# Two cross-attention layers on one core: the first layer's attend run in seven smaller steps instead of five, and other places for the steps around it

## The chip, the core and the metric

The kernel runs on one core of a Trainium2 chip. It uses TensorE (matrix products, PE in the profile), VectorE (DVE), ScalarE (ACT), GpSimd (POOL) and SyncE (SP), which starts transfers. Each engine has its own queue of instructions and works through it in order; engines wait for each other by semaphores. The metric is the device time of one execution in microseconds.

## The reference, cut to what matters

```python
def _L0(hidden, enc, Wq, Wk, Wv, Wo, bo):            # 20 heads of 16, keys: 64 context rows
    q, k, v = heads(hidden @ Wq), heads(enc @ Wk), heads(enc @ Wv)
    probs = softmax(q @ k.T / sqrt(16))
    return merge(probs @ v) @ Wo + bo + hidden
def _L1(hidden, enc, Wq, Wk, Wv, Wq_ca, Wk_ca, Wv_ca, Wout, b_out):   # 8 heads of 40, T = 4 tokens
    enc, ca = enc[:, :60], enc[:, 60:]
    hs = mha(hidden @ Wq, enc @ Wk, enc @ Wv)
    ca_q1 = einsum('btc,th->bch', ca, Wq_ca)[:, indices]    # a row per channel, spread to 1024 rows
    ca_hs1 = mha(ca_q1, hidden, hidden)
    ca_hs2 = mha(ca_hs1 @ Wq, ca @ Wk_ca, ca @ Wv_ca)
    return (hs + ca_hs2) @ Wout + b_out + hidden
x = _L0(x, ctx_768, ...); x = _L1(x, ctx_768, ...)    # x: 4 batches x 1024 rows x 320, ctx_768: 4 x 64 x 192
```

## The kernel before

A prologue projects the context to keys and values and leaves them in HBM. Then both layers run on features by rows, half a batch (512 rows, `s` = 0 or 1) at a time. Products in the narrow float type keep their accuracy by a split: ScalarE casts a tile to its high part (XH, q0H, X1H, q1H) and another engine subtracts to get the low part (XL, q0L, X1L, q1L).

The steps of the first layer, for a half: `split0` (ScalarE casts XH from the input X, GpSimd subtracts: XL, then the low rows of XH), `project0` (three tiles of eight matmuls; in tile 0 the fifth waits for the low parts, semaphore `x_lo`), `maxima0` (scores for the row maxima, reduced by VectorE), `shift0` (the maxima transposed), `attend0`, `normalize0`, `split_o0`, `output0` (three tiles). `attend0` has ten score tiles ("sT", a pair of heads each; four matmuls for pairs 0 to 7, three for 8 and 9), whose exponentials ScalarE writes into P0, and three value steps ("pv", with the row sums). P0 has four slots, so the exponential of score 4 waits until value step 0 has used the first four, and that of score 8 waits for value step 1. `ATTEND0` says how these are cut into steps.

The second layer has its own `split1`, `project1`, `maxima1`, `scores1`, `values1`, `normalize1`, `output1`, and the attention of channels over rows: `naturals` (x transposed into X1N), `channel_maxima` (12 parts of two matmuls of GS by CAS, each reduced by VectorE), `channel_values` (12 groups), `channel_end`. Then come the token steps: `tokens`, `tokens_back`, `token_scores`, `token_softmax` (an exponential on ScalarE, e, and small VectorE operations up to P3), `spread`, and `final` (twice), which adds the token part to x1T; VectorE's addition lets SyncE write the result.

The order is written out by hand: `PRELUDE` once, then `STEADY` in a loop of three turns, in which the first layer of batch b+1 stands among the steps of the second layer of batch b, then what is left of the last batch. Each engine's queue is this one list, cut to the steps in which that engine has a part. A place in the list is thus a place in every queue.

The first layer uses three banks of PSUM in rotation, the second three others (`Ring`): a product into a bank waits until the product three places earlier in its ring has been read. The order of each ring follows from the step tables.

The keys of the next batch's second layer are loaded by `load1`, on SyncE's queue (five transfers), which waits until the second `final` has been read; `blocks1` on GpSimd builds KB1H, KB1L and CAS from them, and `maxima1` of the next batch waits for all of it.

```python
def load1(b):
    R1.wait_before(sp, b, 0)                      # the last product of the batch before, the second final, is read
    sp.dma_start(KT1[:], keys_of(b, 1)).then_inc(pack1_here, 16)      # and four more
def blocks1(b):
    pool.wait_ge(pack1_here, b * 80 + 80)
def maxima1(b, s, qt):
    if qt == 0:
        pe.wait_ge(q1_hi, (b * 2 + s) * 3 + 3)
        pe.wait_ge(pack1_here, b * 80 + 80)
        pe.wait_ge(blocks1_ready, b * 7 + 7)
```

Of the kernel before, what the change touches and what calls it, by code (L numbers as in the profile page):

```python
# [69 lines left out]
class Ring:  # L70
# [42 lines left out]
    def wait_before(self, eng, b, s, *name):  # L113
# [3 lines left out]
        else:  # L117
# [1 line left out]

ATTEND0 = ([("sT", 0), ("sT", 1), ("sT", 2), ("sT", 3)], [("sT", 4), ("sT", 5), ("pv", 0)],
           [("sT", 6), ("sT", 7)], [("sT", 8), ("sT", 9), ("pv", 1)], [("pv", 2)])


def ring0_order():
    for s in range(2):
# [4 lines left out]
        yield ("maxT", s)  # L132
        yield from ((what, s, i) for part in ATTEND0 for what, i in part)
        yield from (("rec", s, t) for t in range(3))
# [3 lines left out]
def ring1_order():  # L138
    for s in range(2):
# [5 lines left out]
        for name, _, *which in STEADY:  # L145
# [31 lines left out]
PRELUDE = [("load0", 0), ("split0", 0, 0), ("blocks0", 0), ("project0", 0, 0, 0), ("project0", 0, 0, 1),  # L177
# [7 lines left out]
           ("maxima0", 0, 1, 3), ("naturals", 0, 0, 0), ("naturals", 0, 0, 1), ("naturals", 0, 0, 2),  # L185
# [7 lines left out]
STEADY = [("handover", 0, 1), ("load_x", 1, 0), ("load0", 1), ("blocks0", 1), ("project1", 0, 1, 0),  # L193
          ("project1", 0, 1, 1), ("split0", 1, 0), ("project1", 0, 1, 2), ("naturals", 0, 1, 0),
          ("naturals", 0, 1, 1), ("naturals", 0, 1, 2), ("naturals", 0, 1, 3), ("maxima1", 0, 1, 0), ("load_x", 1, 1),
# [7 lines left out]
          ("channel_maxima", 0, 5), ("channel_maxima", 0, 6), ("channel_maxima", 0, 7), ("attend0", 1, 0, 2),  # L203
          ("channel_maxima", 0, 8), ("channel_maxima", 0, 9), ("attend0", 1, 0, 3), ("channel_maxima", 0, 10),
          ("channel_maxima", 0, 11), ("split0", 1, 1), ("attend0", 1, 0, 4), ("channel_shift", 0),
          ("reciprocals0", 1, 0), ("normalize0", 1, 0), ("channel_values", 0, 0), ("split_o0", 1, 0), ("channel_values", 0, 1), ("channel_values", 0, 2), ("output0", 1, 0, 0),
          ("output0", 1, 0, 1), ("channel_values", 0, 3), ("channel_values", 0, 4),
          ("output0", 1, 0, 2), ("project0", 1, 1, 0), ("channel_values", 0, 5), ("split1", 1, 0),
          ("project0", 1, 1, 1), ("channel_values", 0, 6), ("channel_values", 0, 7), ("project0", 1, 1, 2), ("maxima0", 1, 1, 0), ("channel_values", 0, 8),
          ("channel_values", 0, 9), ("maxima0", 1, 1, 1), ("channel_values", 0, 10),  # L210
          ("channel_values", 0, 11), ("channel_end", 0), ("tokens", 0), ("tokens_back", 0), ("maxima0", 1, 1, 2),
          ("maxima0", 1, 1, 3), ("token_scores", 0), ("shift0", 1, 1), ("token_softmax", 0), ("attend0", 1, 1, 0),
          ("spread", 0), ("final", 0, 0), ("attend0", 1, 1, 1), ("final", 0, 1), ("project1", 1, 0, 0),
# [204 lines left out]
def layers(nc, a, scr, w, early, early_here, x_here, out):  # L418

    with ExitStack() as ctx:  # L420
# [212 lines left out]
        def _(act):  # L633
# [18 lines left out]
            def attend0(b, s, part):  # L652
                u = b * 2 + s
                for what, i in ATTEND0[part]:
                    R0.wait_full(act, b, what, s, i)
# [290 lines left out]
        def _(pe):  # L946
# [56 lines left out]
            def attend0(b, s, part):  # L1003
# [33 lines left out]

                for what, i in ATTEND0[part]:
                    if what == "pv":
# [371 lines left out]
```

## Time and profile before

| what | value |
|---|---|
| median of 3 runs | 789.1 us (786.53 to 791.39) |
| the profiled execution's own time | 788.78 us |
| its span, first to last instruction | 787.1 us |
| mean granted TensorE clock | 0.925 |
| TensorE busy | 683.1 us, 87% of the span |
| VectorE, ScalarE, GpSimd busy | 335.3, 273.0, 109.4 us |

Busy time of TensorE counts matmuls that overlap once. The clock is a share of 2.4 GHz and has two levels in the records, 1.0 and 0.5, so a mean below 1 says for how much of a stretch the lower one was granted. The span ends 1.7 us short of the execution's own time.

### The profile page before, as it was taken

The page shows a single profiled execution, that of the slowest core. Times are in us where ns is not written, and L with a number is a line of the kernel's source. Part 1 is how long each engine was busy: PE and PEld are TensorE (multiplying, and loading weights), DVE is VectorE, ACT ScalarE, POOL GpSimd, SP SyncE. Part 2 cuts the span into 40 slices and gives each one's busy share as a digit, 9 for nine tenths or more (in the row PEclk, how much of TensorE's full clock was granted, in tenths as well). Part 3 has the DMA queues.
Part 4 walks back from the last instruction along what each step waited for, and adds up shares of the span by engine and source line. Part 5 has one row for each costly group of instructions (what it writes and reads, how often), then busy time and mean ns, then how long its engine had stood idle before and what let it go on. Part 6 is the DMA issues. An engine that isn't in the chain of part 4 may idle for free.

```text
span 787.1 us, 10999 instructions
## 1 busy us (share of the span) xinstructions
PE 683.1 (87%) x4150; PEld 473.3 (60%) x4150; DVE 335.3 (43%) x599; ACT 273.0 (35%) x513; POOL 109.4 (14%) x109
## 2 busy tenths in 40 slices
PE   4917889999999989898989989899989988988795
PEld 4604566677566666566657656575756666665463
DVE  4414055073744343354663344255562444254603
ACT  1031324434315534243333534342334434232061
POOL 7137200013001003032001003040010003000000
PEclk9767889989999999999998999999998999998787
DMA  9471001001000003101000013001000012000001
GB/s 287 147 218 57 1 1 51 1 19 51 1 1 1 1 1 117 41 20 51 1 1 1 1 34 116 9 27 44 1 1 1 1 50 67 1 11 0 1 1 67
DMA packets 21293, 29.56 MB, mean 38 GB/s; under 512 B 10467, under 2 KB 13219, under 8 KB 21248
## 3 DMA queue, kind: packets, MB, share of 16 engines
q1 hardware_dynamic: 18736, 20.45, 8.5%
q0 software_dynamic: 2512, 8.44, 3.1%
q8 instruction: 37, 0.61, 0.3%
q14 instruction: 8, 0.07, 0.0%
HBM read 17.52 MB, written 9.76 MB: 35 GB/s over the span
## 4 chain that ended last, share of the span: by engine, by line
issue 48%; PE 25%; POOL 8%; DVE 8%; ACT 2%; POOLq 0%; DMA 0%; DVEq 0%; ACTq 0%; SPq 0%
PE bank L956 19%; POOL XL L623 2%; PE bank L1177 2%; DVE cmax L892 1%; POOL XH L626 1%; DVE o L812 1%; POOL CAS_sb L597 1%; POOL KB0L_sb L597 1%; POOL KB0H_sb L597 1%; DVE nmax L849 1%; ACT q0H L669 1%; DVE PO L868 1%; DVE nmax L783 1%; PE bank L1027 1%; PE bank L1130 1%
## 5 line engine op out<-in xcount | busy, mean ns | idle before, releaser
L662 ACT ACTIVATE P<-bank 128x512 f32<-128x512 f32 x80 | 45.7, 596 | 102.2 <-PE bank L1032 71.5
L734 ACT ACTIVATE PO<-bank 128x384 f32<-128x384 f32 x128 | 54.5, 497 | 46.5 <-PE bank L956 46.1
L892 DVE TENSOR_REDUCE cmax<-bank 128x1 f32<-128x512 f32 x96 | 59.5, 677 | 24.4 <-PE bank L956 24.4
L1177 PE MATMUL bank<-PO,X1N_sb 128*64 128x192 f32 x512 | 57.6, 365 | 0.0
L783 DVE TENSOR_REDUCE nmax<-bank 128x8 f32<-128x512 f32 x64 | 40.2, 681 | 23.6 <-PE bank L956 23.5
L956 PE MATMUL bank<-nmaxT,ones_sb 128*128 128x512 f32 x112 | 45.9, 410 | 0.0
L1177 PEld LDWEIGHTS bank<-PO,X1N_sb 128*64 128x64 f32 x512 | 35.9, 149 | 16.3 <-issue 9.6
L956 PE MATMUL bank<-GS_sb,CAS_sb 96*128 96x512 f32 x96 | 37.7, 464 | 5.2 <-DVE cmax L892 4.2
L623 POOL TENSOR_TENSOR XL<-X_sb,XH 128x1024 fp32r<-128x1024 f32 x8 | 18.8, 2353 | 163.9 <-ACT XH L639 163.7
L956 PE MATMUL bank<-XH,Wq0H 128*128 128x512 f32 x72 | 26.7, 427 | 17.1 <-ACT XH L639 17.1
L956 PE MATMUL bank<-CAS_sb,GS_sb 97*128 97x384 f32 x128 | 38.8, 404 | 3.0 <-DMA CAS_sb<-cmaxT 2.3
L829 DVE SCALAR_TENSOR_TENSOR X_sb<-bank,bo_sb,X_sb 128x512 f32<-128x512 f32 x24 | 18.0, 749 | 53.3 <-PE bank L956 53.2
L956 PE MATMUL bank<-PO,V_sb 128*128 128x512 f32 x80 | 37.2, 606 | 3.8 <-ACT PO L705 2.1
L956 PE MATMUL bank<-q0H,Wo0H 128*128 128x512 f32 x72 | 29.1, 462 | 11.2 <-ACT q0H L669 11.2
L956 PE MATMUL bank<-q0H,KB0H_sb 128*128 128x512 f32 x80 | 34.2, 427 | 3.6 <-issue 2.8
L841 DVE TENSOR_TENSOR q1L<-bank,q1H 128x512 fp32r<-128x512 f32 x24 | 16.6, 692 | 46.1 <-ACT q1H L688 46.1
L855 DVE RECIPROCAL rec<-bank 128x128 f32<-128x128 f32 x8 | 7.7, 957 | 63.9 <-PE bank L1130 63.9
L956 PE MATMUL bank<-q0H,KB0L_sb 128*128 128x512 f32 x80 | 33.6, 420 | 0.0
L597 POOL TENSOR_TENSOR KB1H_sb<-KT,mKB_sb 128x256 fp32r<-128x256 f32 (+1 forms) x12 | 6.5, 543 | 193.4 <-DMA VW_sb<-scratch_VW 192.7
L956 PEld LDWEIGHTS bank<-CAS_sb,GS_sb 97*128 97x128 f32 x128 | 23.7, 206 | 15.9 <-issue 6.6
L705 ACT ACTIVATE PO<-bank 128x512 f32<-128x512 f32 x32 | 19.2, 599 | 36.4 <-PE bank L956 36.4
L646 ACT CAST q0H<-bank 128x512 fp32r<-128x512 f32 x24 | 14.1, 586 | 49.9 <-PE bank L956 49.9
(174 smaller groups left out, 1351.5 us busy)
## 6 DMA issues: line engine op xcount, KB each, us to landing
X_sb<-in_xT POOLq DMA_DIRECT2D x8, 768.0 KB, 4.9
out_T<-x1T SPq DMA_DIRECT2D x8, 512.0 KB, 2.9
scratch_V<-pV SPq DMA_DIRECT2D x1, 1280.0 KB, 7.6
V_sb<-scratch_V SPq DMA_DIRECT2D x4, 320.0 KB, 3.1
GS_sb<-q1H SPq DMA_DIRECT2D x16, 64.0 KB, 2.0
out_T<-x1T SPq DMA_DIRECT2D x8, 128.0 KB, 2.8
KT<-scratch_KT POOLq DMA_DIRECT2D x4, 192.0 KB, 2.6
KT<-scratch_KT SPq DMA_DIRECT2D x4, 192.0 KB, 2.6
```

What stands on the lines that cost most here:

```text
L597: nc.gpsimd.tensor_tensor(dst, x, y, ALU.mult).then_inc(ready, 1)
L623: nc.gpsimd.tensor_tensor(XL[:], X[:, 0:2, half(s)], XH[:, 0:2].bitcast(F32), ALU.subtract)\
L646: nc.scalar.copy(q0H[:, t], R0.bank("q", s, t)[:]).then_inc(q0_hi, 1)
L662: R0.read(nc.scalar.activation(P0[:, i % SLOTS], R0.bank("sT", s, i)[:], ACT.Exp, scale=SCALE0), "sT", s, i)
L705: R1.read(nc.scalar.activation(P1[:, p], R1.bank("sT", s, p)[:], ACT.Exp, scale=SCALE1), "sT", s, p)
L734: R1.read(nc.scalar.activation(PCA[:, n % CSLOTS], R1.bank("csT", p, kt)[:, 0:PC], ACT.Exp, scale=SCALE1), "csT", p, kt)
L783: R0.read(nc.vector.tensor_reduce(nmax0[:, qt, 8 * t:8 * t + 8], R0.bank("max", s, qt, t)[:].rearrange("p (h k) -> p h k", k=NK), axis=AX. ...
L829: R0.read(nc.vector.scalar_tensor_tensor(x, R0.bank("wo", s, t)[:], bo0[:, t:t + 1], x, ALU.add, ALU.add), "wo", s, t)
L841: R1.read(nc.vector.tensor_tensor(q1L[:, t], R1.bank("q", s, t)[:], q1H[:, t].bitcast(F32), ALU.subtract), "q", s, t)
L892: R1.read(nc.vector.tensor_reduce(cmax2[:, m, s:s + 1], R1.bank("cmax", m, s)[:], axis=AX.X, op=ALU.max), "cmax", m, s)
L956: last = nc.tensor.matmul(ring.bank(*name)[0:rows, 0:cols], lhsT, rhs, start=(i == 0), stop=(i == len(parts) - 1))
L1177: last = nc.tensor.matmul(sums1[64 * i:64 * i + 64, 0:C], X1N[:, kt, head:head + 64], PCA[:, n % CSLOTS, C * i:C * i + C], start=(kt == 0) ...
```

## The change

The attend run becomes seven steps: three scores, two scores, value step 0 with score 5, two scores, score 8 with value step 1, score 9, value step 2. In the loop's table these stand in turn with the output tiles and channel maxima of the second layer (half 0) and with the token steps and `project1` (half 1). `split0` of the next batch moves behind the third tile of `project1`, `split1` of half 0 behind the third tile of `project0`, and `channel_end` behind the last two `maxima0`. The reciprocals of half 1 move ahead of the naturals. No instruction is added or removed.

```diff
-ATTEND0 = ([("sT", 0), ("sT", 1), ("sT", 2), ("sT", 3)], [("sT", 4), ("sT", 5), ("pv", 0)],
-           [("sT", 6), ("sT", 7)], [("sT", 8), ("sT", 9), ("pv", 1)], [("pv", 2)])
+ATTEND0 = ([("sT", 0), ("sT", 1), ("sT", 2)], [("sT", 3), ("sT", 4)], [("pv", 0), ("sT", 5)], [("sT", 6), ("sT", 7)],
+           [("sT", 8), ("pv", 1)], [("sT", 9)], [("pv", 2)])
...
-          ("project1", 0, 1, 1), ("split0", 1, 0), ("project1", 0, 1, 2), ("naturals", 0, 1, 0),
+          ("project1", 0, 1, 1), ("project1", 0, 1, 2), ("split0", 1, 0), ("naturals", 0, 1, 0),
...
-          ("output1", 0, 1, 1), ("output1", 0, 1, 2), ("channel_maxima", 0, 4), ("attend0", 1, 0, 1),
+          ("attend0", 1, 0, 1), ("channel_maxima", 0, 4), ("attend0", 1, 0, 2), ("output1", 0, 1, 1),
+          ("channel_maxima", 0, 5), ("attend0", 1, 0, 3), ("output1", 0, 1, 2), ("channel_maxima", 0, 6),
...
+          ("channel_end", 0), ("shift0", 1, 1), ("tokens", 0), ("attend0", 1, 1, 0), ("tokens_back", 0),
+          ("attend0", 1, 1, 1), ("token_scores", 0), ("attend0", 1, 1, 2), ("token_softmax", 0), ("attend0", 1, 1, 3),
+          ("spread", 0), ("final", 0, 0), ("attend0", 1, 1, 4), ("final", 0, 1), ("project1", 1, 0, 0),
+          ("attend0", 1, 1, 5), ("project1", 1, 0, 1), ("handover", 1, 0), ("load1", 1), ("attend0", 1, 1, 6),
```

ScalarE's queue at the head of the loop, before; L688 is the cast of q1H in `project1`, L639 the cast of XH, L692 a copy of the naturals, L646 the cast of q0H:

```order
L688 CAST q1H<-bank 128x512 x2
L636 ISA
L111 ISA
L639 CAST XH<-X_sb 128x1536
L688 CAST q1H<-bank 128x512
L692 COPY X1N_sb<-bank 128x8x40 x2
```

The same place with the change (line numbers are two higher):

```order
L690 CAST q1H<-bank 128x512 x3
L638 ISA
L111 ISA
L641 CAST XH<-X_sb 128x1536
L694 COPY X1N_sb<-bank 128x8x40 x2
```

The cast of XH, on which GpSimd's subtractions hang, has moved behind the third cast of q1H.

TensorE's queue around the second `final` (P3S by VW), before; P by V_sb and P by OH are a value step with its sums, X1H by W1H is `project1`:

```order
L1027 MATMUL bank<-P,V_sb 32x512 x4
L1032 MATMUL bank<-P,OH_sb 32x128 x16
L87 REGISTER_ALU
L956 MATMUL bank<-P3S,VW_sb 128x512 x2
L956 MATMUL bank<-P3S,VW_sb 64x512
L87 ISA
L956 MATMUL bank<-X1H,W1H 128x512 x2
```

With the change; q0H by KB0H, by KB0L and nmaxT by ones are the score of pair 8:

```order
L958 MATMUL bank<-q0H,KB0H_sb 128x512
L958 MATMUL bank<-q0H,KB0L_sb 128x512
L958 MATMUL bank<-nmaxT,ones_sb 128x512
L104 REGISTER_ALU
L1029 MATMUL bank<-P,V_sb 32x512 x4
L1034 MATMUL bank<-P,OH_sb 32x128 x16
L87 REGISTER_ALU
L958 MATMUL bank<-P3S,VW_sb 128x512 x2
L958 MATMUL bank<-P3S,VW_sb 64x512
L87 ISA
L958 MATMUL bank<-X1H,W1H 128x512 x2
```

Before, the value step ahead of the second `final` is step 0; now it is step 1, with scores 6, 7 and 8 ahead of it.

TensorE's queue from the last attend steps to the naturals (ident by x1T) of the next batch, before; the first two rows are value step 1:

```order
L1027 MATMUL bank<-P,V_sb 32x512 x4
L1032 MATMUL bank<-P,OH_sb 32x128 x16
L956 MATMUL bank<-X1H,W1H 128x512 x2
L956 MATMUL bank<-X1H,W1L 128x512 x3
L956 MATMUL bank<-X1H,W1H 128x512
L956 MATMUL bank<-X1L,W1H 128x512 x2
L87 REGISTER_ALU
L1082 MATMUL bank<-ident_sb,x1T 128x128 x3
L104 REGISTER_ALU
L1027 MATMUL bank<-P,V_sb 32x512 x4
L1032 MATMUL bank<-P,OH_sb 32x128 x8
L1082 MATMUL bank<-ident_sb,x1T 128x128 x6
```

With the change:

```order
L1029 MATMUL bank<-P,V_sb 32x512 x4
L1034 MATMUL bank<-P,OH_sb 32x128 x8
L958 MATMUL bank<-X1H,W1H 128x512 x2
L958 MATMUL bank<-X1H,W1L 128x512 x3
L958 MATMUL bank<-X1H,W1H 128x512
L958 MATMUL bank<-X1L,W1H 128x512 x2
L87 REGISTER_ALU
L1084 MATMUL bank<-ident_sb,x1T 128x128 x9
```

Value step 1 is gone from this stretch (it stands ahead of the second `final`), and value step 2, the row with x8, stands ahead of the third tile of `project1`.

## Rows read from the trace of the kernel before

**Rows 1.** The page, its first line: span and instructions.
```profile
span 787.1 us, 10999 instructions
```
**Rows 2.** Busy time by stretch: us, each engine's busy time, PEclk, DMA share, GB/s.
```profile
core 0: us, PE busy (x) PEld busy (x) DVE busy (x) ACT busy (x) POOL busy (x), PEclk, DMA share, GB/s
357.10:530.90 173.80, 159.55 (x1009) 110.90 (x1009) 78.85 (x133) 65.68 (x126) 21.25 (x22) 0.96 0.08 26
385.10:412.10 27.00, 25.77 (x186) 17.00 (x184) 15.56 (x26) 9.71 (x17) 0.09 (x1) 1.00 0.00 1
444.00:447.10 3.10, 3.10 (x27) 1.93 (x25) 1.31 (x3) 1.94 (x5) 0.00 (x0) 1.00 0.02 5
451.20:471.10 19.90, 17.11 (x117) 11.74 (x112) 8.02 (x20) 5.30 (x13) 0.00 (x0) 0.91 0.06 22
487.00:498.10 11.10, 8.64 (x53) 7.06 (x54) 6.93 (x12) 2.13 (x4) 0.81 (x1) 0.85 0.24 78
```
**Rows 3.** Timeline, 352 to 360 us: start, length, what [idle before, releaser].
```profile
352.56 1.48 ACT L639 CAST XH<-X_sb 128x1536 fp32r<-128x1536 f32 x1
353.93 0.59 ACT L688 CAST q1H<-bank 128x512 fp32r<-128x512 f32 x1
354.11 2.37 POOL L623 TENSOR_TENSOR XL<-X_sb,XH 128x1024 fp32r<-128x1024 f32 x1 [0.30 <-ACT XH L639]
...
356.56 1.29 POOL L626 TENSOR_TENSOR XH<-X_sb,XH 64x512 fp32r<-64x512 f32 x1
...
357.61 0.86 PE L956 MATMUL bank<-XH,Wq0L 128*128 128x512 f32 x3
```
**Rows 4.** TensorE's timeline from the tokens to the second `final`.
```profile
452.44 1.11 PE L1200 MATMUL bank<-ident_sb,CO_sb 128*97 128x128 f32 x8 [0.42 <-ACT CO_sb L727]
...
457.03 1.48 PE L1221 MATMUL bank<-A_sb,PO 128*97 128x32 f32 x12
...
465.14 0.63 PE L956 MATMUL bank<-EX_split,P 97*96 97x512 f32 x2
466.46 0.97 PE L956 MATMUL bank<-P3S,VW_sb 96*128 96x512 f32 x3 [0.69 <-ACT P3S L757]
467.27 0.40 PE L956 MATMUL bank<-q0H,KB0H_sb 128*128 128x512 f32 x1
...
468.20 0.39 PE L956 MATMUL bank<-q0H,KB0H_sb 128*128 128x512 f32 x1
...
469.21 1.06 PE L1027 MATMUL bank<-P,V_sb 128*32 128x512 f32 x8
...
471.08 0.96 PE L956 MATMUL bank<-P3S,VW_sb 96*128 96x512 f32 x3
```
**Rows 5.** The token softmax: its exponential, and the last of VectorE's operations.
```profile
459.60 0.25 ACT L752 ACTIVATE e<-d 97x64 f32<-97x64 f32 x1
461.15 0.23 DVE L929 TENSOR_TENSOR P<-p,P 97x64 fp32r<-97x64 f32 x1
```
**Rows 6.** From the second `final` to the next batch's output tile, timeline of each engine.
```profile
471.61 1.88 DVE L936 TENSOR_TENSOR x1T<-bank,x1T 128x512 f32<-128x512 f32 x3 [2.73 <-PE bank L956]
475.08 0.37 SPq L546 DMA_DIRECT2D KT<-scratch_KT  x1
480.47 1.79 POOL L597 TENSOR_TENSOR KB1H_sb<-KT,mKB_sb 128x256 fp32r<-128x256 f32 x3 [64.77 <-DMA VW_sb<-scratch_VW]
484.20 2.75 POOL L597 TENSOR_TENSOR CAS_sb<-TOK_sb,mCAS_sb 96x1536 fp32r<-96x1536 f32 x1
487.00 1.85 PE L1095 MATMUL bank<-KB1H_sb,q1H 128*128 128x192 f32 x12 [0.58 <-POOL CAS_sb L597]
493.61 0.73 PE L956 MATMUL bank<-q0H,Wo0H 128*128 128x512 f32 x2 [2.38 <-ACT q0H L669]
```
**Rows 7.** VectorE's group X1L; a channel maximum that waits; VectorE's reductions at the end.
```profile
L834 DVE TENSOR_TENSOR X1L<-X_sb,X1H 128x1024 fp32r<-128x1024 f32 x8 | 9.8, 1225 | 12.1 <-ACT X1H L675 12.1
400.59 0.50 PE L956 MATMUL bank<-GS_sb,CAS_sb 96*128 96x512 f32 x1 [0.32 <-DVE cmax L892]
734.80 9.64 DVE L892 TENSOR_REDUCE cmax<-bank 128x1 f32<-128x512 f32 x16
```

More of the change, by code:

```diff
@@ L201 @@
           ("split_o1", 0, 1), ("channel_maxima", 0, 3), ("attend0", 1, 0, 0), ("output1", 0, 1, 0),
[1 row of a table removed]
[L203 to L211, printed above, removed]
@@ L212 @@
-          ("maxima0", 1, 1, 3), ("token_scores", 0), ("shift0", 1, 1), ("token_softmax", 0), ("attend0", 1, 1, 0),
-          ("spread", 0), ("final", 0, 0), ("attend0", 1, 1, 1), ("final", 0, 1), ("project1", 1, 0, 0),
[3 rows of a table removed]
[2 rows of a table added]
+          ("channel_maxima", 0, 7), ("attend0", 1, 0, 4), ("channel_maxima", 0, 8), ("channel_maxima", 0, 9),
+          ("attend0", 1, 0, 5), ("channel_maxima", 0, 10), ("channel_maxima", 0, 11), ("split0", 1, 1),
+          ("attend0", 1, 0, 6), ("channel_shift", 0), ("reciprocals0", 1, 0), ("normalize0", 1, 0),
@@ new lines @@
+          ("channel_values", 0, 0), ("split_o0", 1, 0), ("channel_values", 0, 1), ("channel_values", 0, 2),
[5 rows of a table added]
+          ("channel_end", 0), ("shift0", 1, 1), ("tokens", 0), ("attend0", 1, 1, 0), ("tokens_back", 0),
+          ("attend0", 1, 1, 1), ("token_scores", 0), ("attend0", 1, 1, 2), ("token_softmax", 0), ("attend0", 1, 1, 3),
+          ("spread", 0), ("final", 0, 0), ("attend0", 1, 1, 4), ("final", 0, 1), ("project1", 1, 0, 0),
+          ("attend0", 1, 1, 5), ("project1", 1, 0, 1), ("handover", 1, 0), ("load1", 1), ("attend0", 1, 1, 6),
@@ L217 @@
+          ("project1", 1, 0, 2), ("reciprocals0", 1, 1), ("naturals", 1, 0, 0), ("naturals", 1, 0, 1),
+          ("naturals", 1, 0, 2), ("naturals", 1, 0, 3), ("maxima1", 1, 0, 0),
           ("maxima1", 1, 0, 1), ("maxima1", 1, 0, 2), ("blocks1", 1), ("maxima1", 1, 0, 3), ("normalize0", 1, 1),
```

14 rows, old and new, of tables (PRELUDE, STEADY) are left out of this document.

## The prediction

> **What bounds the kernel now.** I read the span and the execution's own time first [rows 1], then cut one turn of the steady loop into stretches [rows 2]. A turn is 173.8 us and TensorE is busy for 159.55 us of it, so TensorE's single queue sets the time. An edit that only reorders can gain no more than the queue's idle time and what the lower clock costs, and it loses whatever new wait stands in that queue. No arithmetic is added or removed, so the sum is one of waits. Where the clock column is below 1, part of the stretch ran at 1.2 and not 2.4 GHz: 0.91 in the stretch of the token steps and 0.85 in the stretch after the first key maxima.
>
> Then I followed, with the timeline, the three places that the change touches in the loop: the split of x, the channel maxima, and the token steps with what follows them. The loop runs three times, the first layer of batch b+1 beside the second of batch b; the last batch's second layer runs alone at the end.
>
> **The split of x, later by one step.** In the rows, ScalarE casts XH at 352.56, between the second and the third cast of q1H. GpSimd then makes XL (2.37 us) and the low rows of XH (1.29 us), done at 356.56 + 1.29 = 357.85 [rows 3]. In `project0`, tile 0, the first four matmuls need only the high half; the fifth waits for `x_lo`. It is the third of the row at 357.61, at about 358.07 since one starts 0.23 behind the other. So the split is ready 0.2 us before it is needed: no slack. In the change XH stands behind the third q1H cast, which starts at 353.93 and can't come sooner, since it waits for its matmuls; its length is 0.59, so XH starts near 354.42 instead of 352.56, 1.86 us later. GpSimd has nothing else there, so the low part is ready at 359.7, and the fifth matmul moves from 358.07 to about 359.75. The four X1N copies move behind XH too, but that hole lies ahead of the same matmul and is inside it. The next waits (the row maxima, the shift) hang on later matmuls and move along, so nothing takes it back. **+1.7 us a turn** (1.5 to 2.0; below nothing is excluded, since no instruction is removed from the path).
>
> **The split of the first half's output, later too.** `split1` of half 0 moves behind the third tile of `project0`. VectorE's two subtractions, of which X1L alone lasts 1.23 us [rows 7], now stand between the last q0 subtraction and the row maxima of `maxima0`, tile 0, instead of well ahead. Two groups of channel values (3.10 us, all busy [rows 2]) cover the next `maxima0`; 1.9 us of subtraction and two reductions at 0.60 need 3.1 us, and the release comes on top. **+0.35 us** (0 to 1.0).
>
> **Channel maxima.** A pair of matmuls takes 0.47 us of TensorE (two of the four in the 0.93 us between 467.27 and 468.20 [rows 4]), its two reductions 1.2 us of VectorE (16 reductions in 9.64 us [rows 7]), and three banks hold them, so a run of pairs without other work waits for VectorE, as the row at 400.59 with its 0.32 shows. Before, runs are of 1, 3, 2 and 2 pairs among attend steps and the three output tiles stand together. After, they are of 1, 1, 2, 2 and 2. I count each run by the banks: the first two pairs after `output1` lose about 0.3 less, but the run after the lone score 9, 0.70 us long, has too little cover and loses about 0.4 more. The stretch of 27.0 us [rows 2] keeps its length: **+0.1 us** (-1.5 to +1). In the last, lone second layer there are no attend steps, and there the output tiles now hide two pairs: VectorE's 16 reductions in a row begin two pairs sooner. **-1.3 us once.**
>
> **Token steps and the keys of the next batch.** This is the largest term. TensorE's first key maxima of the next batch wait for GpSimd's block of CAS [rows 6], in the row at 487.00. The chain behind it: the second `final` starts on TensorE at 471.08, VectorE adds it from 471.61 to 473.49, SyncE writes the result and issues five loads from 475.08, GpSimd waits for the last of them until 480.47 and builds until 486.95. No link has slack, and `load1` may not start before the second `final` is read. So the key maxima stand **15.9 us behind the second `final`** (471.08 to 487.00 [rows 4, 6]), whatever TensorE does meanwhile. Before, TensorE fills those 15.9 us with three `project1` tiles, the naturals and three attend steps. The change takes the scores 6, 7 and 8 and the second value step out of this stretch and puts them ahead of the second `final`. Scores 6 and 7 are 0.93 each (467.27 to 468.20), score 8, with three matmuls, 0.70, a value step 1.87 (469.21 to 471.08): 4.4 us. What remains is 15.9 - 0.6 - 4.4 = 10.9 us, and TensorE waits 5.0 us where it waited 0.58.
>
> So the gain of the interleaving counts only as far as it brings the second `final` forward. That one stands 19.9 us behind the last channel values [rows 2]. TensorE is busy for 17.11 us of it at a clock of 0.91, so the lower clock costs 1.8 us (9% of 19.9) and the work at full clock is 15.3 us at most; the modelled ends of matmuls reach some 0.15 us into each of five holes, and I take 14.6 (5.3 us are waits and the lower clock). The change adds the 4.4 us moved: 19.0 us. Waits that stay or are new: 1.2 for the row maxima ahead of the shift (VectorE's five reductions end 3.5 us after the first matmul, and TensorE has 2.3 us of maxima and channel values for them), 0.7 for P3S (the row at 466.46), and 0.8 new ahead of `spread`: the exponential e now stands on ScalarE behind those of scores 4 and 5 and the copy of o, VectorE's six small operations end 1.5 us behind it (459.85 to 461.38 [rows 5]), and TensorE has only two scores, 1.87 us, to fill that time. Sum 21.7 against 19.9: **+1.8 us a turn**. Ends: with no wait at all 19.0, that is -0.9; with 1.7 us more of waits, +3.5.
>
> **The clock.** In the rows a hole of 2.38 us ahead of 493.61 is followed by the lower clock (0.85 over that stretch, so half the clock for 3.3 of its 11.1 us [rows 2, 6]). A hole of 5.0 us stands a few us earlier, and the slow stretch then starts ahead of the output tile, and its 1.9 us of matmuls (eight starts of 0.23) take up to twice that. Part is hidden, as VectorE's reductions and products set the pace there. **+0.7 us a turn** (0 to 2.5). The Trainium skill, Perfetto Trace Analysis, section Matmul Optimizations, says that the engine scales its power with its use, so that matmuls should stand back to back in batches; it speaks against a change that gathers the waiting into one hole, and the row at 493.61 with its clock agrees.
>
> **The prelude** holds two of the eight attend runs. Alone, the first gains about 0.9 (value step one score earlier, with that score as its cover); in the second the scores of the second layer wait on ScalarE behind the exponential of score 4, about 0.75. Nothing, -1.5 to +1.5.
>
> **Sum.** A turn: 1.7 + 0.35 + 0.1 + 1.8 + 0.7 = 4.65 us, three turns 13.95, less 1.3 at the end: +12.65. The profiled execution took 788.78 us, 0.3 below the median of 789.1, so 788.78 + 12.65 = **801.4 us**, 1.6% slower.
>
> **Rivals.**
> 1. *The interleaving pays: not slower.* If the key blocks were ready within 10.9 us of the second `final` and not 15.9, TensorE would reach the key maxima at 21.7 + 10.9 = 32.6 us instead of 35.8: -3.2, and no clock term. A turn: 1.7 + 0.35 + 0.1 - 3.2 = -1.05; in all -3.15 - 1.3: 784.3 us. For it: GpSimd was idle 64.77 us before it built [rows 6], so it is not short of time. Against it: it can't begin until the load lands. 8%. The Trainium skill, Perfetto Trace Analysis, section Optimization Strategy, says that interleaving regimes with different limits may improve performance; by that rule alone this rival would hold, and the row at 487.00 speaks against it.
> 2. *The token steps run without waits.* The second `final` comes 0.9 us sooner, the split of x still costs 1.7: 1.7 + 0.35 + 0.1 - 0.9 + 0.7 = 1.95 a turn, 5.85 - 1.3: 793.3 us. For it: two scores between neighbouring token steps are more cover than most of them had; against: the e chain of [rows 5]. 22%.
> 3. *The hole costs the clock over several steps.* 2.5 instead of 0.7 a turn: 806.8 us. For it: the lower clock followed the 2.38 us hole; against: TensorE has little to do right behind the hole, so it can't lose much. 18%.
>
> **How the numbers follow.** My forecast has 50%, the rivals 8, 22 and 18%, and 2% lie elsewhere on the fast side. The range reaches from a little under rival 2 to a little over rival 3: 792 to 808. About 1%, 7.9 us, is what a measurement of this kernel can tell from no change (its three runs spread over 4.9 us); the border is 797.0. Slower by over 1%: nearly all of the forecast and rival 3, a few of rival 2: 68%. Within 1%: the rest of rival 2, most of rival 1: 27%. Faster: 5%.
>
> **What would show it.** The wait of the fifth matmul of `project0`, tile 0, for GpSimd's low rows of XH, 1 to 2 us, three times (before, the row at 357.61 shows none). The wait of the first key maxima for CAS_sb near 5.0 us, three times (before 0.58). A hole of about 0.8 us ahead of `spread`. The stretch of the channel maxima unchanged at 27 us. The prediction is wrong if the stretch from the second `final` to the key maxima is clearly under 15.9 us, or if the split of x is ready in time.

## The result, and the profile after

| what | before | after |
|---|---|---|
| median | 789.61 us, 4 runs (786.53 to 791.39) | 812.37 us, 4 runs (811.71 to 812.73) |
| the profiled execution's own time | 788.78 us | 812.73 us |
| its span | 787.1 us | 811.0 us |
| mean granted TensorE clock | 0.925 | 0.906 |

The changed kernel takes 1.0292 times as long, 95% interval 1.0258 to 1.0325: 22.8 us slower, where 12.65 were forecast. The direction was right; the size was not, and 812.4 lies above the range.

The page of the changed kernel, its first line (answers to [rows 1]):

```profile
span 811.0 us, 11002 instructions
```

The four computing engines have as many instructions as before (TensorE 4150, VectorE 599, ScalarE 513, GpSimd 109).

Busy time by stretch, columns as in [rows 2]: a whole turn, the stretch of the channel maxima, the end of the channel values to the second `final`, from there to the first key maxima, from there to the first output tile of the next batch, and from there to the first output tile of layer 1:

```profile
367.30:548.60 181.30, 163.03 (x1009) 112.97 (x1009) 79.17 (x132) 66.02 (x126) 21.38 (x22) 0.93 0.08 25
396.40:423.40 27.00, 25.90 (x187) 17.07 (x185) 15.55 (x27) 10.23 (x17) 1.15 (x1) 1.00 0.00 1
462.90:484.50 21.60, 19.77 (x167) 13.71 (x165) 8.04 (x20) 8.06 (x18) 0.00 (x0) 1.00 0.00 1
484.50:500.70 16.20, 10.65 (x71) 7.35 (x67) 4.82 (x7) 6.71 (x12) 6.00 (x7) 0.91 0.46 142
500.70:509.30 8.60, 7.13 (x41) 6.12 (x41) 5.92 (x10) 1.81 (x4) 0.81 (x1) 0.50 0.27 91
509.30:532.20 22.90, 20.47 (x109) 14.16 (x109) 6.28 (x11) 6.15 (x11) 0.00 (x0) 0.88 0.00 1
```

A turn takes 181.3 us instead of 173.8 [rows 2]. The channel maxima still take 27.00. The second `final` stands 21.6 behind the channel values, as forecast (21.7; before 19.9). The fifth line is the surprise: after the long wait the whole stretch runs at a clock of 0.50, the lower level throughout, and takes 8.6 us where before it took 6.61 (487.00 to 493.61 [rows 6]).

TensorE's timeline there, start, length, what, and in brackets the idle time ahead and its releaser (answers to [rows 6]):

```profile
500.69 2.82 PE L1097 MATMUL bank<-KB1H_sb,q1H 128*128 128x192 f32 x12 [4.49 <-POOL CAS_sb L599]
503.44 3.42 PE L1057 MATMUL bank<-rec,E_sb 32*128 32x128 f32 x24
506.80 1.01 PE L1107 MATMUL bank<-ident_sb,nmax 128*8 128x128 f32 x4
509.28 1.22 PE L958 MATMUL bank<-q0H,Wo0H 128*128 128x512 f32 x2 [1.47 <-ACT q0H L671]
```

The hole ahead of the key maxima is 4.49 us (4.67 and 4.93 in the other turns). The stretch of the hole alone, columns as above:

```profile
496.20:500.69 4.49, 0.01 (x1) 0.00 (x1) 0.00 (x0) 0.47 (x2) 4.20 (x4) 0.68 0.19 44
```

Its mean clock is 0.68, so the lower level holds for some 2.9 us of it: it begins inside the hole. The maxima and the 24 products of `normalize0` (rec by E_sb) behind it run at half the clock, and the output tile's q0H is made from those products.

GpSimd's timeline of the chain that the hole waits for (answers to the GpSimd rows of [rows 6]):

```profile
494.16 1.78 POOL L599 TENSOR_TENSOR KB1H_sb<-KT,mKB_sb 128x256 fp32r<-128x256 f32 x3 [68.22 <-DMA VW_sb<-scratch_VW]
...
497.89 2.75 POOL L599 TENSOR_TENSOR CAS_sb<-TOK_sb,mCAS_sb 96x1536 fp32r<-96x1536 f32 x1
```

```profile
488.49 0.37 SPq L548 DMA_DIRECT2D KT<-scratch_KT  x1
489.05 0.37 SPq L549 DMA_DIRECT2D TOK_sb<-scratch_TOK  x1
...
490.66 0.33 SPq L552 DMA_DIRECT2D VW_sb<-scratch_VW  x1
```

The second fence is the first, the second and the last of the five loads on SyncE's queue. The second `final` starts at 484.50, so GpSimd begins 9.66 us behind it where it was 9.39 before (471.08 to 480.47 [rows 4, 6]); the rest of the chain is the same.

The split of x, ScalarE, GpSimd and TensorE (answers to [rows 3]):

```profile
363.99 1.48 ACT L641 CAST XH<-X_sb 128x1536 fp32r<-128x1536 f32 x1
```

```profile
367.99 1.27 POOL L628 TENSOR_TENSOR XH<-X_sb,XH 64x512 fp32r<-64x512 f32 x1
```

```profile
365.84 0.55 PE L1084 MATMUL bank<-ident_sb,x1T 128*128 128x128 f32 x3 [0.43 <-ACT X1N_sb L694]
...
367.80 0.62 PE L958 MATMUL bank<-XH,Wq0L 128*128 128x512 f32 x2
369.31 0.50 PE L958 MATMUL bank<-XH,Wq0L 128*128 128x512 f32 x1 [0.89 <-POOL XH L628]
```

The low rows of XH are ready at 369.26, and TensorE waits 0.89 us for them, after 0.43 us for a copy of the naturals that now stands behind the cast of XH; before, it waited for neither. In the token steps, the wait ahead of `spread` (EX_split by P) that the prediction put at 0.8 us:

```profile
479.90 0.71 PE L958 MATMUL bank<-EX_split,P 97*96 97x512 f32 x2 [0.49 <-DVE P L931]
```

Differences of the starts of the same steps in both traces, added up over the three turns, against the terms of the forecast:

| stretch | forecast, us | after less before, us |
|---|---|---|
| split of x (with the 0.2 that the prelude takes longer) | +5.1 | +5.7 |
| split of the first half's output | +1.05 | +2.0 |
| channel maxima | +0.3 | -0.4 |
| channel values to second `final` | +5.4 | +5.45 |
| second `final` to key maxima | 0 | +1.9 |
| key maxima to output tile, and on to the first tile of layer 1 | +2.1 (the clock) | +5.9 and +2.0 |
| first channel values, and the rest of a turn | 0 | -0.8 |
| the last batch's lone second layer | -1.3 | +2.1 |
| sum | +12.65 | +23.9 |

The sum of the right column is that of the spans, 811.0 less 787.1; the medians differ by 22.8.

### The profile page after: what moved, and what is told of

It is laid out like the page before. It is cut to its first block, busy times and chain, and to the rows that moved or that the text cites. A ratio compares the mean times of both kernels' runs of the same rounds, so it can differ in the third digit from the quotient of the medians.

```text
span 811.0 us, 11002 instructions
## 1 busy us (share of the span) xinstructions
PE 695.8 (86%) x4150; PEld 480.8 (59%) x4150; DVE 336.3 (41%) x599; ACT 273.8 (34%) x513; POOL 109.4 (13%) x109
## 4 chain that ended last, share of the span: by engine, by line
issue 48%; PE 27%; POOL 8%; DVE 7%; ACT 2%; POOLq 0%; DMA 0%; DVEq 0%; ACTq 0%; SPq 0%
PE bank L958 19%; POOL XL L625 2%; PE bank L1179 2%; PE bank L1057 1%; PE bank L1097 1%; POOL XH L628 1%; DVE cmax L894 1%; POOL CAS_sb L599 1%; POOL KB0L_sb L599 1%; POOL KB0H_sb L599 1%; ACT q0H L671 1%; DVE PO L870 1%; DVE nmax L785 1%; PE bank L1029 1%; DVE o L814 1%
## 5 line engine op out<-in xcount | busy, mean ns | idle before, releaser
L664 ACT ACTIVATE P<-bank 128x512 f32<-128x512 f32 x80 | 47.5, 599 | 95.9 <-PE bank L1034 57.8
L1179 PEld LDWEIGHTS bank<-PO,X1N_sb 128*64 128x64 f32 x512 | 35.1, 147 | 16.2 <-issue 9.5
L958 PE MATMUL bank<-q0H,Wo0H 128*128 128x512 f32 x72 | 30.9, 488 | 8.5 <-ACT q0H L671 8.5
L958 PEld LDWEIGHTS bank<-CAS_sb,GS_sb 97*128 97x128 f32 x128 | 23.9, 207 | 16.3 <-issue 6.8
L707 ACT ACTIVATE PO<-bank 128x512 f32<-128x512 f32 x32 | 19.0, 598 | 39.6 <-PE bank L958 39.6
L843 DVE TENSOR_TENSOR q1L<-bank,q1H 128x512 fp32r<-128x512 f32 x24 | 16.6, 692 | 37.8 <-ACT q1H L690 37.8
```

The source lines that it names most:

```text
L664: R0.read(nc.scalar.activation(P0[:, i % SLOTS], R0.bank("sT", s, i)[:], ACT.Exp, scale=SCALE0), "sT", s, i)
L707: R1.read(nc.scalar.activation(P1[:, p], R1.bank("sT", s, p)[:], ACT.Exp, scale=SCALE1), "sT", s, p)
L843: R1.read(nc.vector.tensor_tensor(q1L[:, t], R1.bank("q", s, t)[:], q1H[:, t].bitcast(F32), ALU.subtract), "q", s, t)
L958: last = nc.tensor.matmul(ring.bank(*name)[0:rows, 0:cols], lhsT, rhs, start=(i == 0), stop=(i == len(parts) - 1))
L1179: last = nc.tensor.matmul(sums1[64 * i:64 * i + 64, 0:C], X1N[:, kt, head:head + 64], PCA[:, n % CSLOTS, C * i:C * i + C], start=(kt == 0) ...
```

## The experiments

All ratios are to the kernel before, run beside it on the same chip. An added product is a matmul whose result is used nowhere.

**The keys loaded early** (the changed kernel; the hole's cause is taken away). KT and TOK get a load of their own behind `channel_shift` and a semaphore of their own; GpSimd builds as soon as the last products that read the old blocks are done ("sT" the scores of layer 1, "csT" the channel values' scores of GS by CAS). The loads that stay in `load1` are waited for in `values1`.

```diff
-          ("attend0", 1, 0, 6), ("channel_shift", 0), ("reciprocals0", 1, 0), ("normalize0", 1, 0),
+          ("attend0", 1, 0, 6), ("channel_shift", 0), ("load_keys1", 1), ("reciprocals0", 1, 0), ("normalize0", 1, 0),
...
+            def load_keys1(b):
+                R1.wait_last(sp, b, "sT", 1, PAIRS1 - 1)
+                sp.dma_start(KT1[:], keys_of(b, 1)).then_inc(keys1_here, 16)
+                sp.dma_start(TOK[:], scratch("TOK", b)).then_inc(keys1_here, 16)
...
-                pool.wait_ge(pack1_here, b * 80 + 80)
+                pool.wait_ge(keys1_here, b * 32 + 32)
+                R1.wait_last(pool, b, "sT", 1, PAIRS1 - 1)
...
+                        R1.wait_last(pool, b, "csT", PAIRS1 - 1, KT - 1)
...
-                    pe.wait_ge(pack1_here, b * 80 + 80)
                     pe.wait_ge(blocks1_ready, b * 7 + 7)
...
+                if s == 0:
+                    pe.wait_ge(pack1_here, b * 48 + 48)
```

> The changed kernel with the next batch's keys and tokens loaded right behind channel_shift instead of behind the second final, so that GpSimd builds its blocks long before TensorE wants them; values and the rest are loaded where they were, and values1 waits for them. Theory: the hole of 4.5 us ahead of the key maxima goes, and with it the lower clock behind it (maxima to output tile 1.98 us, and 0.65 us after, a turn): 4.9 + 2.6 = 7.5 us a turn, 22 us in all, about 790 us (ratio 0.973). Rival 1, the hole costs its own length alone: 4.9 us a turn, 14.7 us, 798 us. Rival 2, the loss sits in the alternation itself (rings, ScalarE's order in the attend steps): under 4 us gained, above 808 us.

Measured 791.4 us, ratio 1.0041 (1.0019 to 1.0063). The hole is gone, and the key maxima and the products of `normalize0` run at full clock. Its stretches in the same turn: second `final` to key maxima, to the output tile, to layer 1's output tile:

```profile
478.15:489.61 11.46, 10.39 (x70) 7.33 (x67) 4.64 (x7) 6.00 (x11) 0.81 (x1) 1.00 0.58 180
489.61:496.20 6.59, 4.21 (x43) 3.54 (x42) 5.52 (x11) 2.49 (x6) 0.00 (x0) 0.91 0.30 114
496.20:519.31 23.11, 20.48 (x109) 14.19 (x109) 6.32 (x11) 6.16 (x11) 0.00 (x0) 0.88 0.00 1
```

11.46 instead of 16.2, and 6.59 instead of 8.6: the hole is 4.7 us a turn and the half clock behind it another 2.0. What TensorE still idles in the second line, 6.59 - 4.21 = 2.38 us, is the wait for q0H that the kernel before has too [rows 6]; the lower clock now falls in and behind that one (0.91 and 0.88; the third stretch takes 23.0 to 23.4 us).

**The same in the kernel before**, where the hole was 0.58:

> The kernel before with the keys and tokens of the next batch loaded early, as in keys_early. Theory: in the order before, the chain behind the second final ends only about 0.6 us after TensorE gets there, so freeing it gains 0.6 to 0.7 us a turn, 2 us, about 787 us (ratio 0.9975); the chain costs much only where the attend steps have left that stretch. Rival: the early load helps any order by a lot (over 10 us).

786.5 us, ratio 0.996 (0.9932 to 0.9989): 15.3 us from the second `final` to the key maxima instead of 15.7 to 15.9. The load is late in both kernels; the early load gains 20.9 us in the new order, which has moved the cover ahead of the second `final`, and 3 us in the old one.

**The hole filled, not removed.** Twenty added products of 128 x 384 behind the naturals, in front of the wait for CAS. They lengthen nothing that the key maxima wait for, so this separates the clock from the wait.

```diff
+                if s == 0 and qt == QT - 1 and not isinstance(b, int):
+                    for _ in range(20):
+                        nc.tensor.matmul(sums1[:, P:4 * P], W1H[:, 0, 0:P], X1H[:, 0, 0:3 * P], start=True, stop=True)
```

> The changed kernel with 20 added matmuls (X1H by W1H, 384 columns, into a bank that nobody reads then) behind the last naturals of half 0 in each turn, so that TensorE works while it waits for the key blocks. The added products are not used. They take about 20 x 0.16 = 3.3 us of a hole of 4.5 us and delay nothing if the clock holds. Theory, the lower clock behind the hole costs 2.6 us a turn by itself: 8 us less than the changed kernel though work was added, about 804.5 us (ratio 0.990). Rival, the clock's part is hidden behind VectorE and the longer stretch has another cause: 812 us or a little more.

802.8 us, ratio 1.017 (1.0142 to 1.0199): 9.6 us faster than the changed kernel, with sixty matmuls more. TensorE's timeline:

```profile
488.82 3.79 PE L1089 MATMUL bank<-X1H,W1H 128*128 128x384 f32 x20
493.67 1.85 PE L1100 MATMUL bank<-KB1H_sb,q1H 128*128 128x192 f32 x12 [1.07 <-POOL CAS_sb L599]
495.45 1.92 PE L1057 MATMUL bank<-rec,E_sb 32*128 32x128 f32 x24
497.30 0.60 PE L1110 MATMUL bank<-ident_sb,nmax 128*8 128x128 f32 x4
500.28 1.22 PE L958 MATMUL bank<-q0H,Wo0H 128*128 128x512 f32 x2 [2.38 <-ACT q0H L671]
```

The key maxima stand 16.3 to 16.5 us behind the second `final` (16.2 to 16.6 in the changed kernel), so the chain that they wait for is untouched. Behind it the starts are 1.78, 1.85 and 2.98 us apart; in the changed kernel 2.75, 3.36 and 2.48. The lower clock thus costs 0.97 in the maxima and 1.51 in `normalize0`, and only 0.50 comes back from the later wait for q0H: 1.98 us in each of the three turns. That accounts for 5.9 of the 9.6 us; 1.1 more is in the stretch behind it, and the rest is in stretches elsewhere. So 9.6 is what filling was worth in all, and not all of it is traced to the hole.

**One attend step put back behind the second `final`** (score 8 and value step 1, behind the first tile of `project1`):

```diff
-          ("spread", 0), ("final", 0, 0), ("attend0", 1, 1, 4), ("final", 0, 1), ("project1", 1, 0, 0),
+          ("spread", 0), ("final", 0, 0), ("final", 0, 1), ("project1", 1, 0, 0), ("attend0", 1, 1, 4),
```

> The changed kernel with one attend step (score 8 and value step 1, 2.66 us of TensorE) put behind the second final and the first project1 tile. Theory: the key maxima stand a fixed 16.4 us behind the second final, so what is taken from ahead of that final is gained whole although the same work is done: 2.66 us a turn, 8 us, and the hole shrinks from 4.5 to about 1.8 us, which takes part of the lower clock along (up to 2.6 us a turn). Between 796 and 804 us (ratio to the kernel before 1.009 to 1.019). Rival, that the place of the second final doesn't matter and the hole comes from GpSimd being late for its own reasons: 812 us.

801.7 us, ratio 1.0182 (1.0151 to 1.0213). The second `final` comes 2.2 us sooner. The hole is 1.62, 1.54 and 0 us. In the two turns in which TensorE waits, the key maxima stand 16.6 and 16.5 us behind the `final`: nearly fixed, as the prediction had it. In the third the work between them itself took 17.0 us, with the lower clock in its first 6.9. In the turn with 1.54 the stretch behind still ran at the lower clock (8.49 us), in that with 1.62 it took 6.82, so the length of this one hole does not decide it alone:

```profile
492.71:501.20 8.49, 7.02 (x40) 6.02 (x41) 5.90 (x10) 1.78 (x4) 0.81 (x1) 0.51 0.31 100
```

**The split of x put back**, and **moved alone** in the kernel before:

```diff
-          ("project1", 0, 1, 1), ("project1", 0, 1, 2), ("split0", 1, 0), ("naturals", 0, 1, 0),
+          ("project1", 0, 1, 1), ("split0", 1, 0), ("project1", 0, 1, 2), ("naturals", 0, 1, 0),
```

> The changed kernel with one step put back: split0 of the next batch stands again between the second and third tile of project1. Theory: the later XH cast costs 1.9 us a turn because GpSimd's low part then comes after the fifth matmul of project0 wants it. Three turns: 5.6 us less than the changed kernel, about 806.7 us (ratio 0.993), and the wait for XH's low rows gone from project0. Rival, that the split's delay is taken up elsewhere and the whole loss lies in the token steps: same time as the changed kernel, 812.4 us.

> The kernel before with only split0 of the next batch moved behind the third tile of project1. Theory: plus 1.9 us a turn, 5.6 us, about 795 us (ratio to the kernel before 1.007). Rival, the later XH cast costs only where the rest of the change stands: 789.6 us, as before. Second rival, that it frees the third q1H cast and helps: below 788 us.

Put back: 804.9 us, ratio 1.0199 (1.0174 to 1.0225), and 1.84 and 1.88 us a turn at its place. Alone: 792.1 us, ratio 1.0031 (1.0007 to 1.0055), and 1.77 and 1.71 at its place. The term of 1.7 holds at its place both ways; the totals, -7.5 and +3.2, lie on either side of three times that. The lower clock falls in other stretches: with the split moved alone, the first channel values (`channel_shift` to channel values 3) take 39.6 us in the three turns together instead of 41.8; with it put back, the last batch's lone second layer takes 91.3 instead of 93.6.

**The split of half 0's output put back** between the channel values and `project0`:

```diff
-          ("output0", 1, 0, 2), ("project0", 1, 1, 0), ("channel_values", 0, 5), ("project0", 1, 1, 1),
-          ("channel_values", 0, 6), ("channel_values", 0, 7), ("project0", 1, 1, 2), ("split1", 1, 0),
+          ("output0", 1, 0, 2), ("project0", 1, 1, 0), ("channel_values", 0, 5), ("split1", 1, 0), ("project0", 1, 1, 1),
+          ("channel_values", 0, 6), ("channel_values", 0, 7), ("project0", 1, 1, 2),
```

> The changed kernel with split1 of half 0 put back between channel values 5 and the second tile of project0. Theory: VectorE's row maxima come 1.9 us sooner, the second row maxima of TensorE no longer wait: 0.67 us a turn, 2.0 us in all, about 810.4 us. Rival: split1 there delays ScalarE's q0H cast by as much, 812.4 us.

807.0 us, ratio 1.0255 (1.0218 to 1.0292); 0.57 a turn at its place. The total moved by 5.4 us, where its place shows 1.7 in the three turns.

**The output tiles of layer 1 in a row again:**

```diff
-          ("attend0", 1, 0, 0), ("output1", 0, 1, 0), ("attend0", 1, 0, 1), ("channel_maxima", 0, 4),
-          ("attend0", 1, 0, 2), ("output1", 0, 1, 1), ("channel_maxima", 0, 5), ("attend0", 1, 0, 3),
-          ("output1", 0, 1, 2), ("channel_maxima", 0, 6),
+          ("attend0", 1, 0, 0), ("output1", 0, 1, 0), ("output1", 0, 1, 1), ("output1", 0, 1, 2),
+          ("attend0", 1, 0, 1), ("channel_maxima", 0, 4), ("attend0", 1, 0, 2), ("channel_maxima", 0, 5),
+          ("attend0", 1, 0, 3), ("channel_maxima", 0, 6),
```

> The changed kernel with the three output tiles of layer 1 written in a row again behind the attend step they followed before; the pairs of channel maxima come behind them among the remaining attend steps. Theory that the alternation of output tiles with pairs of maxima neither costs nor gains, since VectorE's reductions set a stretch of 27.0 us: 812 us within 2 (ratio 1.029). Rival, that in the tail each output tile waits for the addition of the tile before it and the alternation hides something there: 814 to 816 us, or if it costs there, 808 to 810.

805.9 us, ratio 1.0212 (1.018 to 1.0244): the theory of no effect falls, this is 6.5 us faster than the changed kernel. In the trace 0.36, 0.45 and 0.38 us of it lie in the channel maxima. The two turns with the largest rest have it in the stretch behind, `channel_shift` to channel values 3, which this run does in 12.89, 12.28 and 12.30 us; the same stretch of the changed kernel and of this run:

```profile
423.36:437.39 14.03, 13.30 (x73) 9.40 (x74) 5.63 (x9) 5.22 (x13) 2.51 (x2) 0.76 0.01 2
```

```profile
420.00:432.28 12.28, 10.96 (x73) 7.88 (x74) 5.63 (x9) 5.10 (x13) 2.50 (x2) 1.00 0.01 2
```

The same 73 recorded matmuls, 1.75 us apart by the clock alone (0.76 against 1.00). In the tail the two runs differ by 0.2 us over the last 94, so little if anything was hidden there by the alternation.

**Keys early and both splits back**, together:

> The changed kernel with the keys loaded early and both splits (split0 of the next batch, split1 of half 0) where they stood before. Theory: keys_early stood at 791.4 us; less 1.8 us a turn for the split of x and 0.67 for split1: 791.4 - 5.4 - 2.0 = 784 us, so faster than both kernels (ratio to the kernel before 0.994). Rival, that the terms don't add, since a wait removed in one place comes back in the next: 789 us or more.

784.0 us, ratio 0.9939 (0.9915 to 0.9963): what is left of the change (the finer attend steps among the token steps) then pays 2.5 us a turn at its place, the second `final` 1.8 later and the key maxima 4.3 sooner behind it. The median is 5.6 us lower, not three times 2.5.

**The next hole filled**: in that version and in the kernel before, the 2.38 us that TensorE waits for q0H ahead of the output tile (the hole of [rows 6]) get twelve added products, in the form above, behind `shift1` of half 0.

> The version with the keys loaded early and both splits back (783.96 us, 0.9939 of the kernel before), with twelve matmuls of 128 x 384 added behind the channel shift of half 0 of each loop turn, whose products are used nowhere. In that version a hole of about 2.4 us stands there in TensorE's row, and the stretch from the first output tile of half 1 to that of layer 1 took about 23.3 us with a record of 1.2 GHz in it. Theory that filled holes keep the granted clock up: the record goes, the stretch falls by 1.3 to 1.6 us a turn, about -4 us, so about 780 us (0.989). Rival, that the additions of VectorE and the evictions of ScalarE set the pace of that stretch: 784 us or, as the added work may hold the next product up, up to 787.

> The kernel before with the same twelve matmuls of 128 x 384 behind the channel shift of half 0 of each loop turn, products used nowhere. Theory that the hole of 2.4 us there is what the record of 1.2 GHz behind it (3.4 us long) comes from: the record goes, about -1.3 to -1.6 us a turn, so about 785 us (0.994). Rival, that the stretch is paced by VectorE and ScalarE, or that the record falls elsewhere: the same as the kernel before within 1 us, or up to 3 us slower.

776.9 us, ratio 0.9845 (0.9814 to 0.9877), and 785.5 us, ratio 0.9957 (0.9936 to 0.9977). The stretch from the output tile to that of layer 1 takes 20.55 us in all three turns of the first where it took 22.0 to 23.3, and 20.4 to 21.1 in the second where it took 22.0; the rival, that VectorE and ScalarE set its pace, falls. In the second, with all its other steps in their places, that is -3.65 us in these stretches and -3.7 by the medians.

**Output tiles in a row in the fastest version:**

> The fastest version so far (keys early, both splits back, twelve added matmuls whose products are used nowhere; 776.9 us) with the three output tiles of layer 1 in a row again, as in the run that took 805.9 where the changed kernel took 812.4. Of those 6.5 us, 1.2 stood in the stretches of the channel maxima themselves (0.36, 0.45 and 0.38 in the three turns) and the rest in stretches behind them where the clock of 1.2 GHz fell less. Theory that the alternation costs by its waits alone and the rest depends on where the lower clock happens to fall: -1.2 us, about 775.7. Rival, that the scattered waits for VectorE are what calls the lower clock in the stretch behind them: that stretch goes to 12.3 us in all three turns (13.20 and 14.07 in two of them so far), 772 to 774 us.

774.4 us, ratio 0.9839 (0.9794 to 0.9884). At its place -0.38 us in each turn, as the theory had it. The stretch behind it took 12.30, 14.67 and 12.30 us, in one turn 1.46 more than without the edit, in another 1.77 less: the rival's 12.3 in all three turns did not come. The medians of these two versions do not tell them apart. Its three stretches behind the second `final`, and TensorE at the filled hole:

```profile
468.52:479.99 11.47, 10.40 (x71) 7.33 (x67) 4.64 (x7) 6.00 (x11) 0.81 (x1) 1.00 0.58 185
479.99:486.58 6.59, 6.30 (x55) 5.58 (x54) 5.51 (x11) 2.49 (x6) 0.00 (x0) 1.00 0.30 104
486.58:507.13 20.55, 17.93 (x110) 12.21 (x110) 6.32 (x11) 6.16 (x11) 0.00 (x0) 1.00 0.00 1
```

```profile
483.60 0.60 PE L1117 MATMUL bank<-ident_sb,nmax 128*8 128x128 f32 x4
483.96 2.33 PE L1121 MATMUL bank<-X1H,W1H 128*128 128x384 f32 x12
486.58 0.73 PE L969 MATMUL bank<-q0H,Wo0H 128*128 128x512 f32 x2 [0.29 <-ACT q0H L682]
```

From the second `final` to layer 1's output tile it is 38.6 us at full clock; the changed kernel takes 47.7 (16.2 + 8.6 + 22.9).

## Why the forecast missed

**The step that failed is the clock.** "+0.7 us a turn", with the reason that the slow stretch starts ahead of the output tile and that VectorE's reductions and products set the pace there, so that part is hidden. Two things were wrong in it. The lower clock starts inside the hole (0.68 over its 4.49 us), not a few us behind it: it holds for the whole 8.6 us from the key maxima on, so it also slows the maxima and the 24 products of `normalize0`, which the term left out. And only 0.50 us of it is hidden, because q0H, for which the output tile waits, is made from those very products. Measured in the two stretches it is 2.6 us a turn (5.9 + 2.0 in three; the 2.0 is +1.2, +1.0 and -0.2), and filling the hole gave 1.98 of it back in every turn with the chain unchanged. Rival 3, "the hole costs the clock over several steps", had 2.5 a turn and was the better case; its own time of 806.8 was still short because of the three terms below. The Trainium skill, Perfetto Trace Analysis, section Matmul Optimizations, says that the engine scales its power with its use and that matmuls should stand back to back in batches. By that rule filling the hole gains, and the run agrees, with 9.6 us, of which 5.9 stand right behind the hole.

**Three other terms were mis-sized.** The end: -1.3 forecast, +2.1 measured. Of that, 1.5 us is a lower clock in the last batch's scores of layer 1 (7.94 us instead of 6.38), which the forecast didn't look for. The order of these steps is not what brings it: the changed kernel with only the split of x put back has the same order there and takes 91.3 us for this part instead of 93.6, and the kernel before with that split moved takes 93.4 instead of 91.4. Of the gain that the forecast did name, 0.2 us is there: each output tile takes the bank three products back, that of the tile before it, and so waits for VectorE's addition of that one, as TensorE's timeline of the changed kernel shows for the third tile:

```profile
757.30 0.91 PE L958 MATMUL bank<-q1H,W2H 128*64 128x512 f32 x3 [0.38 <-DVE x1T L887]
```

The chain from the second `final` to the key maxima was taken as fixed at 15.9: it measured 16.2 to 16.6, +0.3 to +1.0 a turn. The first load is issued as before (3.99 us behind the `final` where it was 4.00); the last, VW, lands 3.4 to 3.9 us after its issue where it took 2.9 to 3.2, and GpSimd starts right behind it. Why it lands later was not tried. Nor is it right that no link of the chain has slack: `blocks1` waits for all five loads, but builds from KT and TOK alone. In the turn shown TOK, the later of the two, lands 2.4 us after its issue, at 491.45, and GpSimd starts at 494.16. A wait for these two alone would bring the key blocks some 2.7 us sooner, by an estimate from these rows; no run tries that by itself. The split of half 0's output: 0.35 forecast, 0.67 measured, 0.57 taken back by its own experiment.

**What held.** The split of x (1.7 forecast, 1.7 to 1.9 at its place in both experiments, though the wait that was to show it is 0.87 to 0.89 us and not 1 to 2, as part of the delay is taken in the wait for the naturals' copy ahead of it), the second `final` (+1.8 forecast, +1.75 to +1.95, though the wait ahead of `spread` is 0.49 us and not 0.8), the stretch of the channel maxima (27.0), and the hole (5.0 forecast, 4.5 to 4.9) with its mechanism: the key blocks are ready a nearly fixed time behind the second `final`, and the run with one attend step put back and the run with the early load both show it. Rival 1 needed the key blocks sooner; with the early load it came about, and there that part of the order does pay.

**What stays open.** Where the lower clock falls in stretches without a long hole of their own, such as the first channel values (12.3 to 14.7 us for the same work, from turn to turn of one run). No run here pins it to one cause.

## What to carry to other kernels

Before work is moved ahead of an event, look for the chain that starts at that event with a fixed length: what it had as cover becomes a hole, and the hole is then priced with what runs at half the clock behind it, product by product, above all where another engine waits for those products. Where a wait can't be shortened, matmuls without a use in the hole can be worth more than they cost, as here; better still was to start the chain earlier, here by loading the keys as soon as their last reader is done, which together with the split order of before turned 1.029 into 0.994, and with one hole filled into 0.985.

## What the runs showed of the hardware

Added work made the kernel faster: sixty matmuls in the three holes of the changed kernel, 812.4 to 802.8 us; thirty-six in the kernel before, 789.2 to 785.5. Between equal turns of one program the granted clock differs in stretches that hold the same instructions (14.26, 14.03 and 12.29 us for the first channel values of the changed kernel), so a per-turn cost is read at its place, start to start, and not from the total. With the split of x moved alone, the total came out at +3.2 us where its place showed 1.7 in each turn. The last batch's lone second layer took 91.2 to 91.8 us in eight of the fourteen traces and 93.3 to 93.7 in the other six, and both kernels' orders are found in both groups.
